# A gated delta-rule mixer with experts: groups of eight heads behind barriers, or one unrolled pipeline with the experts as a stage ahead

## The chip, the core and the metric

The kernel runs on one core of a Trainium2 chip. Its engines have a queue each and run by semaphores: TensorE (PE; PEld is its weight load), VectorE (DVE), ScalarE (ACT), GpSimd (POOL) and SyncE (SP), which here only issues transfers. The metric is the device time of the program in microseconds (us), as the median over runs; a profile is one further execution with its own span.

## What is computed

The input is 4 batches of 512 tokens of 256 features. They are normalised (`xn`); a recurrent mixer with 16 heads per batch and experts with a gate both read `xn`, and the output is `x + mixer * silu(experts)`.

```python
mixed = hidden_states @ W_qkv                      # [4,512,256] @ [256, 3*16*128]
xc = causal depthwise conv, 4 taps, over tokens; mixed = silu(xc)
q = _l2norm(q) * DK ** (-0.5); k = _l2norm(k)      # 16 heads of 128
beta = sigmoid(hidden_states @ W_b)
g = -exp(A_log) * softplus(hidden_states @ W_a + dt_bias)
def step(S, inp):                                  # per head, over 512 tokens
    S = S * exp(g_t)
    delta = (v_t - k_t @ S) * b_t
    S = S + outer(k_t, delta)
    o_t = q_t @ S
o = o * silu(hidden_states @ W_z)
o = o * rsqrt(mean(o * o) + EPS) * norm_weight
s = o.reshape(..) @ W_out                          # [4,512,2048] @ [2048,256]
# experts, x = xn: 8 of 176 hidden units with top-2 weights comb, one shared of 352
g = silu(x @ w_gate) * (x @ w_up)
routed = einsum('teh,ehd,te->td', g, w_down, comb)
shared = silu(x @ sw_gate) * (x @ sw_up) @ sw_down
out = x + s * silu(routed + shared)
```

## The kernel before

A head (64 of them: 4 batches by 16) has four chunks of 128 tokens, c = 0 to 3. The recurrence is done chunk by chunk: within a chunk it becomes the inverse of a triangular 128x128 matrix, across chunks a state of 128x128.

`front` (to about 69 us) normalises, transposes, makes gates and routing and writes what is needed by rows to DRAM. The mixer is then a sequence of nine blocks, each a call of `step_block` with heads in groups of eight (GH): the front half of one group (A) beside the back half of the group before (C). The first block has A only, the last C only; blocks 1 to 6 are one hardware loop (`nc.Fori`). Between blocks `clear()` puts two barriers over all engines around a `sem_clear`. A block has ten steps s of four chunks each. In step s, head a1 = s - 1 is projected (`project`, L509: three 128x512 tiles of six matmuls each, in three rounded passes: high weights by high tokens and the two cross terms) and convolved (`conv`, L929: three taps on VectorE), head a2 = s - 2 is transposed (`turn`, L518), its grams are made (`gram`, L535) and masked by decay (`blocks`, L963). The back half of head s has the state product (`state_in`, L597), `residual` (L974), `solve` (L611), the output products (L622, L624), the new state (L617, `state` L984/L988), `z` (L550, plain fp32, 16 records of 128x128) and the gate times output (L1070). The masked blocks of all eight heads stay in SBUF. After the steps come the norms and `W_out` of the eight heads (L722, L733) and the inverse of the 32x32 diagonal blocks of the group on VectorE (transposes L1084, products L1091, subtractions L1093); levels L563 to L591 on TensorE make 128x128 inverses from them.

The experts have 14 tiles of 128 hidden units. They are done for 256 tokens at a time (8 halves of a batch): 112 instances of `moe_tile`, in plain fp32 (L652 gate, L658 up, L662 a 0/1 matrix that gives each hidden unit its routing weight, L632 down), 28 in the first block and 14 in each loop turn; their weights (448 KB a tile) are loaded anew each time. ScalarE takes SiLU (L842), VectorE the products (L1001, L1004).

PSUM has eight banks: one for each of k, q and v projections, B_t for transposes and z, B_g for grams, B_c, B_o for the recurrence and B_l for levels. SyncE issues all transfers in one queue. GpSimd makes the low parts of the weights (L1140), and scales of k, v, q and output (L1134, L1117, L1146, L1152).

## Time and profile before

| | us |
|---|---|
| runs shown: median (lowest to highest) of 3 | 2013.25 (2007.91 to 2022.4) |
| profiled execution, span | 2015.5 |
| TensorE busy | 1702.1 (84%) |
| VectorE busy | 1301.3 (65%) |
| ScalarE busy | 923.8 (46%) |
| GpSimd busy | 413.2 (21%) |
| moved by DMA | 161.58 MB |

The parts of the span, as the timeline shows them: front to 69 us; first block with 28 expert tiles to 282; six turns of 230 us each to 1662; a block without experts to 1871; the last back half to 2015. A busy matmul is not one at full speed: the clock that TensorE was granted stands in a row and in a column of its own.

### The profile page before, as it was taken

What the parts mean: (1) busy time and instruction counts of PE and PEld (TensorE: products, weight loads), DVE (VectorE), ACT (ScalarE), POOL (GpSimd) and SP (SyncE); (2) the same over time, 40 slices, a digit from 0 to 9 for tenths busy, and PEclk for the clock granted to TensorE, in tenths of its full rate; (3) what the DMA queues carried; (4) which work ended last, traced back from release to release, by engine and by line L of the source; (5) the groups of instructions that cost most, each with busy time, mean ns of one, the idle gap of its engine ahead of it and who ended that gap; (6) DMA issues with size and microseconds to landing.
All of it is one profiled execution on the core that took longest, in us unless ns stands there. A gap on an engine that the chain in (4) does not pass through costs nothing. (4 is left out here: it accounts for less than half of the span.)

```text
span 2015.5 us, 33843 instructions
## 1 busy us (share of the span) xinstructions
PE 1702.1 (84%) x11620; PEld 1391.1 (69%) x11620; DVE 1301.3 (65%) x2665; ACT 923.8 (46%) x3146; POOL 413.2 (21%) x351
## 2 busy tenths in 40 slices
PE   4688869998799969999699969999599978984887
PEld 3366558866687758877588657877488667873676
DVE  6277746769377765768377674778477684779221
ACT  2255216751376315751277315762277414761332
POOL 0122012220132212311132202322123302322101
PEclk9999879999799979999699988999699987997688
DMA  4223332222232323223232223213232213210110
GB/s 162 73 92 102 92 100 91 66 80 83 81 116 59 96 76 111 65 65 100 65 113 80 85 84 106 69 52 112 70 112 64 92 62 95 65 53 21 53 33 11
DMA packets 113405, 161.58 MB, mean 80 GB/s; under 512 B 17632, under 2 KB 77072, under 8 KB 113176
## 3 DMA queue, kind: packets, MB, share of 16 engines
q1 hardware_dynamic: 113216, 159.21, 25.9%
q8 instruction: 100, 1.64, 0.3%
q14 instruction: 89, 0.73, 0.1%
HBM read 150.46 MB, written 10.81 MB: 80 GB/s over the span
## 5 line engine op out<-in xcount | busy, mean ns | idle before, releaser
L929 DVE SCALAR_TENSOR_TENSOR mix_ws<-bank,cw,mix_ws 128x511 f32<-128x511 f32 (+2 forms) x576 | 429.1, 745 | 19.3 <-ACT mix_ws L773 7.4
L1134 POOL TENSOR_TENSOR mix_KD<-mix_KD,mix_be 128x512 f32<-128x512 f32 x64 | 66.5, 1040 | 717.1 <-DVE mix_be L954 717.1
L836 ACT ACTIVATE mix_Dl<-bank 128x128 f32<-128x128 f32 x256 | 70.9, 277 | 288.3 <-PE bank L611 284.6
L509 PE MATMUL bank<-mix_XH,mix_WL 128*128 128x512 f32 x384 | 168.6, 439 | 0.0
L1117 POOL TENSOR_TENSOR mix_V<-mix_V,mix_kn 128x512 f32<-128x512 f32 x64 | 66.3, 1040 | 447.4 <-POOLq L1201 447.4
L762 ACT ACTIVATE mix_jk<-bank 128x128 f32<-128x128 f32 x512 | 134.3, 283 | 51.2 <-PE bank L518 51.2
L974 DVE SCALAR_TENSOR_TENSOR mix_R<-bank,mix_ng,mix_V 128x128 f32<-128x128 f32 x192 | 66.6, 347 | 135.5 <-PE bank L597 135.5
L509 PE MATMUL bank<-mix_XH,mix_WH 128*128 128x512 f32 x384 | 151.5, 395 | 0.0
L773 ACT ACTIVATE mix_ws<-bank,cw 128x512 f32<-128x512 f32 x192 | 131.6, 686 | 39.7 <-PE bank L509 26.7
L509 PE MATMUL bank<-mix_XL,mix_WH 128*128 128x512 f32 x384 | 149.8, 390 | 0.0
L988 DVE SCALAR_TENSOR_TENSOR mix_St<-mix_St,mix_GC,bank 128x128 f32<-128x128 f32 x128 | 44.4, 347 | 157.0 <-PE bank L617 157.0
L535 PE MATMUL bank<-mix_KQ 128*128 128x256 f32 x512 | 136.3, 390 | 9.8 <-DVE mix_BP L963 9.7
L652 PE MATMUL bank<-mix_xb,WM 128*128 128x256 f32 x448 | 128.1, 412 | 18.9 <-DMA mix_pair<-comb_rows 9.2
L1140 POOL TENSOR_TENSOR mix_WL<-W,mix_WH 128x768 fp32r<-128x768 f32 x64 | 116.4, 1819 | 128.2 <-ACT mix_WH L856 128.2
L550 PE MATMUL bank<-mix_Wz,mix_xb 128*128 128x128 f32 x1024 | 142.3, 299 | 0.0
L550 PEld LDWEIGHTS bank<-mix_Wz,mix_xb 128*128 128x128 f32 x1024 | 137.6, 216 | 0.0
L907 ACT ACTIVATE mix_SZ<-bank 128x512 f32<-128x512 f32 x64 | 38.2, 597 | 203.0 <-PE bank L722 203.0
L1001 DVE TENSOR_TENSOR mix_HT<-bank,mix_SG 128x256 f32<-128x256 f32 x112 | 47.5, 424 | 127.7 <-PE bank L662 60.8
L658 PE MATMUL bank<-mix_xb,WM 128*128 128x256 f32 x448 | 123.8, 401 | 7.3 <-DVE mix_HT L1004 5.3
L632 PE MATMUL bank<-WM,mix_HT 128*128 128x256 f32 x448 | 125.0, 404 | 2.4 <-DVE mix_HT L1001 2.4
L617 PE MATMUL bank<-mix_Dl,mix_KD 128*128 128x128 f32 x384 | 93.3, 328 | 36.8 <-ACT mix_Dl L836 36.8
L733 PE MATMUL bank<-mix_Wo,mix_SZ 128*128 128x256 f32 x512 | 123.4, 388 | 0.0
(164 smaller groups left out, 3923.9 us busy)
## 6 DMA issues: line engine op xcount, KB each, us to landing
WM<-in_moe_w SPq DMA_DIRECT2D x112, 448.0 KB, 3.3
W<-in_W_heads SPq DMA_DIRECT2D x64, 384.0 KB, 3.3
mix_EB<-eg_rows SPq DMA_DIRECT2D x64, 256.0 KB, 3.9
mix_CB<-cum_rows SPq DMA_DIRECT2D x64, 256.0 KB, 4.7
mix_Wz<-in_W_heads SPq DMA_DIRECT2D x64, 128.0 KB, 4.0
mix_Wo<-in_W_out SPq DMA_DIRECT2D x8, 1024.0 KB, 6.2
mix_xb<-xn_transposed SPq DMA_DIRECT2D x9, 512.0 KB, 6.3
mix_ws<-xn_transposed SPq DMA_DIRECT2D x8, 512.0 KB, 4.9
```

Source lines behind the costliest of these rows:

```text
L509: last = nc.tensor.matmul(bank[:], w[:, k, :], x[:, k, :], start=(i == 0), stop=(i == len(parts) - 1))
L535: last = nc.tensor.matmul(B_g[:, 256 * i:256 * i + 256], KQ[:, a, 0, chunk(c)], KQ[:, a, :, chunk(c)], start=True, stop=True)
L550: last = nc.tensor.matmul(B_t[:, chunk(c)], T["xb"][:, k, chunk(c)], T["Wz"][:, s % 2, k, :], start=(k == 0), stop=(k == KT_ - 1))
L617: nc.tensor.matmul(B_c[:, chunk(2)], KD[:, s, chunk(c)], T["Dl"][:, c % 2], start=True, stop=True).then_inc(S["ds"], 1)
L632: last = nc.tensor.matmul(B_o[:, DM * t:DM * t + DM], T["HT"][:, i % 2, chunk(t)], T["WM"][:, i % 3, 4 * P:6 * P], start=(i % NHT == 0 and ...
L652: last = nc.tensor.matmul(B_c[:, 0:TOKM], w[:, P * k:P * k + P], XM[:, k, tok], start=(k == 0), stop=(k == KT_ - 1))
L658: last = nc.tensor.matmul(B_l[:, 0:TOKM], w[:, P * (2 + k):P * (3 + k)], XM[:, k, tok], start=(k == 0), stop=(k == KT_ - 1))
L733: last = nc.tensor.matmul((B_k, B_q)[c // 2][:, DM * (c % 2):DM * (c % 2) + DM], T["YT"][:, (h - 1) % 2, chunk(c)], T["Wo"][:, h - 1, :], ...
L762: ins = nc.scalar.activation(T["jk"][:, i % 2], src[:, chunk(c)], ACT.Square, accum_out=out[:, c:c + 1])
L773: nc.scalar.activation(T["acc"][:, j], proj[j][:], ACT.Copy, scale=T["cw"][:, a % 2, NTAP * j + 3:NTAP * j + 4]).then_inc(S["t0"], 1)
L929: nc.vector.scalar_tensor_tensor(out=T["acc"][:, j, i:NTOK], in0=proj[j][:, 0:NTOK - i], scalar=T["cw"][:, a % 2, NTAP * j + 3 - i:NTAP * ...
L1140: nc.gpsimd.tensor_tensor(T["WL"][:, s % 2], T["W"][:], T["WH"][:, s % 2].bitcast(FP32), ALU.subtract).then_inc(S["wl"], 1)
```

## The change

- **Experts.** They are a stage of their own, class `Moe` in the block of `front`, ahead of the mixer. The weights stay in SBUF (`WH` high part, `WL` low part, each tile loaded and split once); tokens are split too. 56 instances of 14 tiles by 4 batches, 512 tokens wide. Each product is made in three rounded passes: gate 6 matmuls of 128x512, up 6, the routing matrix 1, down 12 of 128x256. The hidden tile is itself split: high part on ScalarE (`HH`), low part on GpSimd (`HL`).
- **Mixer.** One block, unrolled, t = 0 to 81, no barrier and no clearing of semaphores. In step t head t - 1 is projected, t - 2 turned and masked, t - 14 has its levels, t - 15 its recurrence, t - 16 its norm and t - 17 its output product, spread over the chunks (`y_out`).
- **Inverse.** Group g's is cut into twelve parts at the ends of c in steps 8g + 10 to 8g + 12 (`COLUMNS`). It works on a copy of the blocks with heads on partitions, which goes through DRAM: masked blocks are written per head (`spill`), read by four transfers per group (`blocks_in`), and the results go out and back (`blocks_out`, `blocks_back`, `first_levels`).
- **Storage.** Four tiles of a head (1 MB) are written to DRAM by `spill` and read back by `reload` some eleven steps later.
- **PSUM.** Two banks for projections, two for the output sums, one (B_t) for all transposes, grams and z.
- **Norms.** Square roots are now a power on GpSimd (128x4).

```diff
+        for n in range(NBATCH * NHT):
+            tb, i = divmod(n, NHT)
+            if tb == 0 and i + 2 < NHT:
+                self.split(act, i + 2)
+            if i == 2 and tb + 1 < NBATCH:
+                self.split_tokens(act, tb + 1)
+            act.wait_ge(S["mg"], n + 1)
+            if n >= 2:
+                act.wait_ge(S["hp"], n - 1)
+            nc.scalar.activation(self.SG[:, n % 2], self.PS[2 + n % 2][:], ACT.Silu).then_inc(S["sg"], 1)
+            if n:
+                rounded(n - 1)
+            if i == 1 and tb:
+                out(tb - 1)
...
+            pool.wait_ge(S["hh"], n + 1)
+            if n >= 2:
+                pool.wait_ge(S["md"], n - 1)
+            nc.gpsimd.tensor_tensor(self.HL[:, n % 2], self.H[:, n % 2], self.HH[:, n % 2].bitcast(FP32),
+                                    ALU.subtract).then_inc(S["hl"], 1)
...
+        def down(n):
+            tb, i = divmod(n, NHT)
+            pe.wait_ge(S["hl"], n + 1)
...
+            for c in range(NCH):
+                o = PS[c // 2][:, DM * (c % 2):DM * (c % 2) + DM]
+                for a, (h, w) in enumerate(((hl, wh), (hh, wl), (hh, wh))):
+                    last = nc.tensor.matmul(o, h[:, chunk(c)], w, start=(i == 0 and c % 2 == 0 and a == 0),
+                                            stop=(i == NHT - 1 and a == 2), skip_group_check=True)
+            last.then_inc(S["md"], 1)
...
+            project(PS[2 + n % 2], i, tb, 0).then_inc(S["mg"], 1)
+            if n >= 2:
+                pe.wait_ge(S["mh"], n - 1)
+            last = project(PS[4 + n % 2], i, tb, 2)
+            if i < NEXP_T:
+                last = nc.tensor.matmul(PS[6 + n % 2][:], self.SEL[0:SELR, i, :],
+                                        self.combT[:, NTOK * tb:NTOK * tb + NTOK], start=True, stop=True)
+            last.then_inc(S["mu"], 1)
+            if n:
+                down(n - 1)
+        down(NBATCH * NHT - 1)
+
...
+            def spill(a):
+                sp.wait_ge(S["bp"], NCH * (a + 1))
+                m = NCH * (a % RING)
+                sp.dma_start(D["masked"][m:m + NCH].rearrange("u p i -> p u i"), u_all(a)).then_inc(S["nd"], 16)
+                sp.wait_ge(S["kd"], a + 1)
+                sp.wait_ge(S["vs"], a + 1)
+                sp.wait_ge(S["qg"], a + 1)
+                sp.dma_start(D["spill"][a], BIG[:, stage(a, 0):stage(a, 0) + 4, :]).then_inc(S["sp"][a % 2], 16)
+
+            def reload(n):
+                sp.wait_ge(S["sp"][n % 2], 16 * (n // 2) + 16)
+                if n >= 2:
+                    sp.wait_ge(S["o"], NCH * (n - 1))
+                sp.dma_start(LD[:, n % 2], D["spill"][n]).then_inc(S["ld"][n % 2], 16)
+
+            def blocks_in(g):
+                sp.wait_ge(S["nd"], 16 * GH * (g + 1))
+                if g:
+                    sp.wait_ge(S["inv"], g)
+                h0 = GH * (g % 2)
+                for q in range(4):
+                    r = slice(BL * q, BL * q + BL)
+                    sp.dma_start(NB[r], D["masked"][NCH * h0:NCH * (h0 + GH), r, r]).then_inc(S["ni"], 16)
...
+            for t in range(LAST):
+                if live(t + 1):
+                    weights(t + 1)
+                if live(t - 1):
+                    decays(t - 1)
+                if live(t - 3):
+                    spill(t - 3)
+                if t % GH == 2 and t >= 10 and live(t - 10):
+                    blocks_in((t - 10) // GH)
+                if t % GH == 5 and live(t - 13):
+                    blocks_back((t - 13) // GH)
+                if live(t - 13):
+                    first_levels(t - 13)
+                n = t - 14
+                if live(n):
...
+                k, q = a % RING, stage(a, QG)
+                for c in (c0, c0 + 1):
+                    nc.tensor.matmul(B_t[:, 256 * (c % 2):256 * (c % 2) + 256], BIG[:, k, chunk(c)],
+                                     BIG[:, k:q + 1:q - k, chunk(c)], start=True, stop=True).then_inc(S["gr"], 1)
+
+            def z(n, g_before, y_before):
+                pe.wait_ge(S["wz"][n % 2], 16 * (n // 2) + 16)
+                pe.wait_ge(S["xb"], 16 * (n // NH) + 16)
+                if g_before is not None:
+                    pe.wait_ge(S["bp"], NCH * g_before + NCH)
+                elif y_before is not None:
+                    pe.wait_ge(S["yte"], y_before + 1)
+                if n:
+                    pe.wait_ge(S["zs"], n)
                 for c in range(NCH):
                     for k in range(KT_):
-                        last = nc.tensor.matmul(B_t[:, chunk(c)], T["xb"][:, k, chunk(c)],
-                                                T["Wz"][:, s % 2, k, :], start=(k == 0), stop=(k == KT_ - 1))
+                        last = nc.tensor.matmul(B_t[:, chunk(c)], xb[:, k, chunk(c)], WZ[:, n % 2, k, :],
+                                                start=(k == 0), stop=(k == KT_ - 1))
                 last.then_inc(S["z"], 1)
...
+            for t in range(LAST):
+                a1, a2, up, hc, yh = t - 1, t - 2, t - 14, t - 15, t - 17
+                def last_if(n):
+                    return n if live(n) else None
+
                 for c in range(NCH):
-                    if not has_c and c < len(own):
-                        moe_tile(own[c])
-                    if hc is not None and c:
+                    if live(hc) and c:
                         state_in(hc, c)
-
-                    if a1 is not None and c in (1, 2):
-                        project(a1, c, proj[c], ("pk", "pq", "pv")[c])
-                    if c == 3 and hc is not None:
-                        z(hc)
-                    if hc is not None:
+                    if live(a1) and c in (1, 2):
+                        project(a1, c)
+                    if c == 0 and live(yh - 1):
+                        y_out(yh - 1, 3)
+                    if c and live(yh):
+                        y_out(yh, c - 1)
+                    if c == 3 and live(hc):
+                        z(hc, last_if(a2), last_if(yh))
+                    if live(hc):
                         solve(hc, c)
-
-                    if a2 is not None:
+                    if live(a2):
                         if c == 0:
-                            turn_k(a2)
+                            turn_k(a2, last_if(hc - 1))
                         elif c == 1:
-                            turn(KQ[:, a2, 1, :], "tq", "kr", 5 * a2 + 5)
...
+            def masked(a, c):
+                dve.wait_ge(S["gr"], NCH * a + c // 2 * 2 + 2)
...
+            def invert(g, k):
+
+
+                flat = XT[:].rearrange("p j i -> p (j i)")
+                if k == 0:
+                    if g:
+                        dve.wait_ge(S["xd"], 32 * g)
+                    link(nc.vector.memset(flat, 0.0))
+                    link(nc.vector.memset(flat[:, 0:BL * BL:BL + 1], 1.0))
+                    dve.wait_ge(S["ni"], 64 * (g + 1))
+                for j in range(COLUMNS[k], COLUMNS[k + 1]):
+                    m = BL - 1 - j
+                    prod = TMP[:, 0:(j + 1) * m].rearrange("p (c i) -> p c i", i=m)
+                    link(nc.vector.tensor_tensor(prod, bc(NB[:, j:j + 1, j + 1:BL], [P, j + 1, m]),
+                                                 bc(XT[:, 0:j + 1, j:j + 1], [P, j + 1, m]), ALU.mult))
+                    ins = nc.vector.tensor_tensor(XT[:, 0:j + 1, j + 1:BL], XT[:, 0:j + 1, j + 1:BL], prod,
+                                                  ALU.subtract)
+                    if j < BL - 2:
+                        link(ins)
...
-        def clear():
-            nc.all_engine_barrier()
-            nc.sync.sem_clear(range(every[0], every[-1] + 1))
-            nc.all_engine_barrier()
-
-
-        step_block(nc, T, D, PS, S, 0, None, 0, 2)
-        clear()
-        with nc.Fori(1, GROUPS - 1) as g:
-            step_block(nc, T, D, PS, S, g, g - 1, g + 1, 1)
-            clear()
-        step_block(nc, T, D, PS, S, GROUPS - 1, GROUPS - 2, None, 0)
-        clear()
```

How the change moves instructions shows at three places. The first is TensorE at c = 3 of a step in the middle of the kernel, before: state product, z, solve, level, outputs.

```order
L597 MATMUL bank<-mix_St,mix_KQ 128x128 [waits x_s]
L550 MATMUL bank<-mix_Wz,mix_xb 128x128 [waits x_zs,x_ve,x_wz0]
L550 MATMUL bank<-mix_Wz,mix_xb 128x128 x7
L611 MATMUL bank<-mix_R,mix_BP 128x128 [waits x_r]
L591 MATMUL bank<-mix_BP,mix_pair 64x64 [waits x_lw2e]
L591 MATMUL bank<-mix_BP,mix_pair 64x64 x3
L622 MATMUL bank<-mix_St,mix_KQ 128x128 [waits x_d]
L624 MATMUL bank<-mix_Dl,mix_BP 128x128
```

The same place with the change. `L833` is the state product, `L867` an output product, `L790` z, `L846` solve, `L827` level, `L856` and `L858` outputs; `x_bp` counts masked blocks, `x_r` residuals.

```order
L776 MATMUL bank<-mix_big 128x256
L833 MATMUL bank<-mix_st,mix_big 128x128 [waits x_s]
L867 MATMUL bank<-mix_wo,mix_yt 128x256 [waits x_wos,x_yte]
L790 MATMUL bank<-mix_wz,mix_xb 128x128 [waits x_bp,x_zs,x_xb,x_wz1]
L790 MATMUL bank<-mix_wz,mix_xb 128x128 x7
L846 MATMUL bank<-mix_r,mix_big 128x128 [waits x_r]
L827 MATMUL bank<-mix_big,mix_ws 64x64 [waits x_lw2e]
L827 MATMUL bank<-mix_big,mix_ws 64x64 x3
L856 MATMUL bank<-mix_st,mix_ld 128x128 [waits x_d]
L858 MATMUL bank<-mix_dl,mix_ld 128x128
```

z has moved behind an output product, and it waits for `x_bp` too. It stands ahead of the solve in both.

The second is VectorE around c = 3. Before: the last masked blocks (L963) at the end of c = 2, then residual, three taps, gate times output.

```order
L963 SCALAR_TENSOR_TENSOR mix_BP<-bank,mix_bb,mix_ws 128x256 [waits x_o,x_gr]
L963 SCALAR_TENSOR_TENSOR mix_BP<-bank,mix_bb,mix_ws 128x256
L974 SCALAR_TENSOR_TENSOR mix_R<-bank,mix_ng,mix_V 128x128 [waits x_dl,x_ks]
L929 SCALAR_TENSOR_TENSOR mix_ws<-bank,cw,mix_ws 128x511 [waits x_t0]
L929 SCALAR_TENSOR_TENSOR mix_ws<-bank,cw,mix_ws 128x510 [waits x_tap]
L929 SCALAR_TENSOR_TENSOR mix_ws<-bank,cw,mix_ws 128x509 [waits x_tap]
L1070 TENSOR_TENSOR mix_OG<-bank,mix_SZ 128x512 [waits x_zs,x_o]
```

With the change (`L1103` residual, `L1065` taps, `L1093` masked blocks, `L1132` norm, `L1126` gate times output):

```order
L1103 SCALAR_TENSOR_TENSOR mix_r<-bank,ncum,mix_ld 128x128 [waits x_dl,x_ks]
L1065 SCALAR_TENSOR_TENSOR mix_acc<-bank,mix_cw,mix_acc 128x511 [waits x_t0]
L1065 SCALAR_TENSOR_TENSOR mix_acc<-bank,mix_cw,mix_acc 128x510 [waits x_tap]
L1065 SCALAR_TENSOR_TENSOR mix_acc<-bank,mix_cw,mix_acc 128x509 [waits x_tap]
L1093 SCALAR_TENSOR_TENSOR mix_big<-bank,mix_bb,mix_e 128x2x128 [waits x_gr] x2
L1132 SCALAR_TENSOR_TENSOR mix_rs<-mix_sso,mix_eq 128x4 [waits x_pz,x_so]
L1126 TENSOR_TENSOR mix_og<-bank,mix_sz 128x512 [waits x_yt,x_zs,x_o]
```

The masked blocks now stand behind the three taps of c = 3.

The third is TensorE in a tile of the experts' stage: up product (`L205`) of tile n, then down (`L219`) of tile n - 1.

```order
L205 MATMUL bank<-moe_xh,moe_wl 128x512 [waits m_mh]
L205 MATMUL bank<-moe_xl,moe_wh 128x512
L205 MATMUL bank<-moe_xh,moe_wh 128x512
L205 MATMUL bank<-moe_xh,moe_wl 128x512
L205 MATMUL bank<-moe_xl,moe_wh 128x512
L205 MATMUL bank<-moe_xh,moe_wh 128x512
L219 MATMUL bank<-moe_wh,moe_hl 128x256 [waits m_hl]
L219 MATMUL bank<-moe_wl,moe_hh 128x256
L219 MATMUL bank<-moe_wh,moe_hh 128x256
L219 MATMUL bank<-moe_wh,moe_hl 128x256
```

ScalarE there: SiLU of tile n (`L142`, waits for the gate product, `m_mg`) ahead of the rounding of tile n - 1 (`L131`).

```order
L142 ACTIVATE moe_sg<-bank 128x512 [waits m_hp,m_mg]
L131 ACTIVATE moe_hh<-moe_h 128x512 [waits m_md,m_mh]
L142 ACTIVATE moe_sg<-bank 128x512 [waits m_hp,m_mg]
```

Before, down of a tile followed directly behind its routing product and used the unsplit fp32 hidden.

```order
L652 MATMUL bank<-mix_xb,WM 128x256 [waits x_sg,x_wm2]
L652 MATMUL bank<-mix_xb,WM 128x256
L658 MATMUL bank<-mix_xb,WM 128x256 [waits x_mh]
L658 MATMUL bank<-mix_xb,WM 128x256
L662 MATMUL bank<-mix_pair,WM 128x256
L632 MATMUL bank<-WM,mix_HT 128x256 [waits x_mh]
L632 MATMUL bank<-WM,mix_HT 128x256
```

In its place stand more, wider instructions, and down is one tile late.

## Rows read from the trace of the kernel before

**Rows 1.** The page: busy us, share of the span, instructions; clock by slice.

```profile
PE 1702.1 (84%) x11620; PEld 1391.1 (69%) x11620; DVE 1301.3 (65%) x2665; ACT 923.8 (46%) x3146; POOL 413.2 (21%) x351
...
PEclk9999879999799979999699988999699987997688
```

**Rows 2.** Windows by stage: stretch, length, busy us by engine; clock, DMA share, GB/s.

```profile
0.00:69.00 69.00, 26.79 (x116) 22.14 (x116) 42.00 (x82) 18.57 (x33) 2.71 (x15) 1.00 0.36 123
512.00:742.00 230.00, 203.11 (x1438) 167.63 (x1438) 156.93 (x323) 112.80 (x389) 51.36 (x42) 0.92 0.28 84
549.60:646.70 97.10, 94.91 (x809) 80.99 (x808) 74.22 (x158) 71.33 (x264) 28.57 (x22) 1.00 0.32 95
1871.00:2015.00 144.00, 117.30 (x888) 97.55 (x888) 26.69 (x67) 43.67 (x164) 15.04 (x15) 0.80 0.10 30
```

**Rows 3.** Timeline of a step: start us, us, engine, line; and of the last block.

```profile
568.07 0.39 PE L509 MATMUL bank<-mix_XL,mix_WH 128*128 128x512 f32 x1
...
568.30 0.40 PE L509 MATMUL bank<-mix_XH,mix_WH 128*128 128x512 f32 x1
...
571.05 0.60 PE L518 MATMUL bank<-ident,mix_KQ 128*128 128x128 f32 x4
...
571.49 1.03 PE L535 MATMUL bank<-mix_KQ 128*128 128x256 f32 x4
...
572.35 0.39 PE L617 MATMUL bank<-mix_Dl,mix_KD 128*128 128x128 f32 x2
...
1995.30 1.89 PE L733 MATMUL bank<-mix_Wo,mix_SZ 128*128 128x256 f32 x8
```

**Rows 4.** Timeline of the same step, c = 3: VectorE, ScalarE, and one issue.

```profile
565.77 0.55 SPq L70 DMA_DIRECT2D W<-in_W_heads  x1
...
571.25 0.28 ACT L836 ACTIVATE mix_Dl<-bank 128x128 f32<-128x128 f32 x1 [0.39 <-PE bank L611]
...
578.54 0.87 DVE L963 SCALAR_TENSOR_TENSOR mix_BP<-bank,mix_bb,mix_ws 128x256 f32<-128x256 f32 x2
...
579.33 0.35 DVE L974 SCALAR_TENSOR_TENSOR mix_R<-bank,mix_ng,mix_V 128x128 f32<-128x128 f32 x1
...
579.59 2.31 DVE L929 SCALAR_TENSOR_TENSOR mix_ws<-bank,cw,mix_ws 128x511 f32<-128x511 f32 x3
```

**Rows 5.** Timeline around a gap of TensorE, the same tile elsewhere, and a window.

```profile
98.59 1.04 PE L652 MATMUL bank<-mix_xb,WM 128*128 128x256 f32 x4
...
434.35 0.66 PE L518 MATMUL bank<-ident,mix_KQ 128*128 128x128 f32 x4 [2.88 <-ACT mix_KQ L786]
...
434.84 1.73 PE L652 MATMUL bank<-mix_xb,WM 128*128 128x256 f32 x4
...
435.02:438.40 3.38, 3.38 (x9) 2.23 (x9) 0.78 (x2) 2.15 (x11) 0.00 (x0) 0.50 0.00 0
```

**Rows 6.** Groups of VectorE in an inverse: count, busy us, mean ns, idle before.

```profile
L1093 DVE TENSOR_TENSOR mix_ws<-mix_ws 128x31 f32<-128x31 f32 (+15 forms) x31 | 10.7, 344 | 1.1
L1091 DVE TENSOR_TENSOR mix_ws<-mix_ws 128x31 f32<-128x31 f32 (+15 forms) x31 | 10.6, 341 | 0.9
L1087 DVE MEMSET mix_ws<- 128x1024 f32 x1 | 0.9, 912 | 0.3 <-DVE mix_ws L1084 0.3
```

**Rows 7.** Groups by shape, whole span: SiLU, rounding and low part at 128x512.

```profile
L907 ACT ACTIVATE mix_SZ<-bank 128x512 f32<-128x512 f32 x64 | 38.2, 597 | 203.0 <-PE bank L722 203.0
...
L1129 POOL TENSOR_TENSOR mix_XL<-mix_ws,mix_XH 128x512 fp32r<-128x512 f32 x16 | 19.9, 1263 | 108.1 <-ACT mix_XH L866 108.1
...
L866 ACT ACTIVATE mix_XH<-mix_ws 128x512 fp32r<-128x512 f32 x16 | 9.2, 621 | 4.9 <-DMA mix_ws<-xn_transposed 4.8
```

**Rows 8.** DMA issues: count, KB each, median us from issue to landing.

```profile
mix_Wo<-in_W_out SPq DMA_DIRECT2D x8, 1024.0 KB, 6.2
...
gate_scratch<-mix_OG SPq DMA_DIRECT2D x8, 256.0 KB, 2.1
```

**Rows 9.** Line L1070 in the last block: count, durations, first and last start.

```profile
L1070 DVE TENSOR_TENSOR mix_OG<-bank,mix_SZ x8: 691/691/692, 1889.1 to 1984.2; 128x512 f32<-128x512 f32 x8
```

1311 lines of the change are left out of this document (632 added, 679 removed), and 8 rows, old and new, of the table S.

## The prediction

> **What bounds the kernel now.** I read the page's busy shares first: TensorE has 1702.1 of 2015.5 us, VectorE 1301.3 [rows 1]. The clock row shows levels below full speed in most slices, so a share is not yet work. The windows by stage [rows 2] split this. From 549.6 to 646.7, six whole head steps of one group, TensorE is busy 94.91 of 97.10 us at clock 1.00: a step is 16.2 us and is bound by what TensorE issues. VectorE has 12.4 us of it, GpSimd 4.8. A whole group (512 to 742) takes 230 us: the steps without experts, those with 14 expert tiles, fill, inverse, drain and barriers. Before them lie 69 us of front and the first group, behind them the last two blocks.
>
> The timeline inside a step [rows 3] gives issue prices from start to start: 0.23 us for a 128x512 rounded matmul (568.07 to 568.30); four records of 128x256 fp32 from 571.49 to 572.35, 0.215 each (a plain fp32 matmul leaves two records); four records of 128x128 from 571.05 to 571.49, 0.11 each.
>
> **The change, part by part.**
>
> *Steady step.* All work of a head now stands in every step. Added on TensorE: four output matmuls, 4 x 2 records x 0.216 = 1.73 (they stood in the group's end before, [rows 3], last row), and one transposing of the head's output, four records, 0.44. 16.2 + 1.73 + 0.44 = 18.35 us.
>
> *The new wait.* In c = 3 the z matmuls wait for the last two masked blocks of another head, since grams and z now share one bank; in the order they stand ahead of the last solve. VectorE makes these blocks behind the residual and three taps. The residual waits for the state product before z. From that product's start: 0.39 to its end (as for the like one at 572.35 in [rows 3]), residual 0.35, taps 2.31, blocks 0.87 [rows 4], together 3.92, with handing over 4.0. TensorE has only 0.22 + 0.43 (its issue and one output product) to lay over it: 3.35 us of idle time. Behind z are queued solve, level, output and, through them, the next step. In the kernel before, z had its own bank and TensorE worked during these 2.31 us. Small waits that a step has now fall into this gap: (97.10 - 94.91) / 6 = 0.37 us of idle time, and about as much in which a matmul's modelled end hides a handing over; I take 0.7 off. 18.35 + 3.35 - 0.7 = 21.0 us.
>
> *The clock.* In the group loop a wait of 2.88 us on TensorE is followed by a stretch of 3.4 us in which the granted clock is 0.50, its 1.2 GHz level, and the same four matmuls take 1.73 us instead of 1.04 [rows 5]. A gap of 3.35 us once per step is longer than that one, so I expect a like stretch behind each. Not all in it is matmul issue, so I take 1.4 us (bounds 0, and 1.7, half of 3.4). 22.4 us a step. Full steps are t = 15 to 65, 51 of them: 1142 us.
> The Trainium skill, TensorE: Matmul & The Clock Gate, section HAM oscillation — how this bites in real kernels, says that waits between bursts throttle the engine again on every repeat. The trace agrees for the gap of 2.88 us; no row of before has such a gap in every step. By that rule the term stays 1.4; without it, the rival below.
>
> *Inverse.* It was between steps; now it is split over three steps of eight, at the end of each c, on VectorE. The products and subtractions take 10.6 + 10.7 us with gaps of 2.0, the memset 0.9 [rows 6]; with 1.0 for a copy, which the memset bounds, 25.2 us per group. VectorE idles some 22.4 - 12.4 = 10 us in a step, but its order is fixed: a piece of 2.1 us at the end of c delays the next residual when VectorE is late already. I take 9 us per group (bounds 0 and 25). Its input now goes through DRAM: masked blocks are written per head, and read back in four transfers of 1024 runs of 128 bytes, issued on SyncE's queue behind weights, decays, and a spill that waits for GpSimd's last product. A 256 KB write lands in 2.1 us, one issue takes 0.55 on the queue [rows 4, 8]; with the waits ahead of it and its short runs I get about 10.7 us into the step against 4 when VectorE asks, so 6.5 us with everything on VectorE stopped (bounds 0 and 15). (9 + 6.5) x 6 groups that stand in full steps = 93. Full part 1235.
>
> *Fill and drain.* Steps with only the front half of a head (t = 2 to 14): TensorE's projections (18 x 0.23), turns and grams and VectorE's taps; ten at 12.7 (bounds 9.7, VectorE's own work, and 16.2), three with an inverse at 19, and 6 for its input: 190. Start of the mixer: 19. Drain: before, the steps of the last block were 13.6 us ((1984.2 - 1889.1) / 7 [rows 9]); with output inside 14.0 each, 13 x 14.0 + 19 + 7 for the last inverse = 208, and 13 for the last results. The barriers, `sem_clear` and the refilling between blocks go; their price is in the 230 us groups that this sum does not use.
>
> *Experts.* Before: 112 tiles, each some 18 records of 0.216 to 0.24, about 4 us, inside the blocks ([rows 5]: four in 0.88 us). Now 56 tiles of 512 tokens ahead of the mixer, in rounded passes: TensorE issues 12 x 0.23 + 0.22 + 12 x 0.12 = 4.4 us a tile. But the order ties it in a chain: ScalarE takes SiLU of tile n, which waits for its gate product, before it rounds the hidden of n - 1; then GpSimd makes the low part, then TensorE may start down(n - 1). Gate 1.55, SiLU 0.6, rounding 0.62, low part 1.26 (a 128x512 rounded subtraction) [rows 7] and handing over make 4.2, against 2 x 1.4 + 0.2 of cover; then down, 12 x 0.12 = 1.45: 5.65 us a tile, 316 and 7 at the end, 323. Bounds: 248 (TensorE alone) and 380 (if a rounded 128x256 pass costs the 0.216 of a record of fp32).
>
> *Front.* 69 us [rows 2], 70.5 with the weights' first split.
>
> *Spill.* 1 MB out and 1 MB in per head, where before ran 161.58 MB in all. Its cover is the step: a 1 MB load took 6.2 us from issue to landing [rows 8] of 22. Costed at nothing; if that cover is gone it is the second rival.
>
> **Sum**: 70.5 + 323 + 19 + 190 + 1235 + 208 + 13 = 2059 us of span, against the profile's 2015.5; the median of the runs shown is 2.3 lower than the span, so 2057.
>
> **The rivals.**
> 1. *Faster: the clock does not fall, and the inverse lies in VectorE's idle time.* For it: with 3.35 us idle a step on TensorE, VectorE has 9 us idle; [rows 5] show only gaps between groups, not short gaps among busy stretches. Against: six of six such gaps of 2.9 us lowered the clock. It decides if the z wait is below some 2.5 us. Then 51 x 1.4 = 71 and about 54 of the 93 go: 1934 us. If the z wait fell away too, 51 x 3.35 more would go, to 1763; nothing in the order speaks for that.
> 2. *Slower: SyncE's single queue and the landing of transfers become the bound.* Per step some nine issues, three with waits for other engines (spill for GpSimd, reload for the spill of a slot, blocks for the head before) stand in one queue, and DMA traffic per head rises from 2.5 to some 3.5 MB, with writes of 512 byte and reads of 128 byte runs. For it: the weights of head t + 1 are issued first and can hide; the reload at t - 14 is wanted one step later. If each full step lost 1.8 us more, 92 in all: 2150 us. It decides when issues and waits on SyncE pass 22 us a step. Against: DMA share was 0.32 in the full steps [rows 2].
> 3. *VectorE and GpSimd keep each other out.* In before, GpSimd never worked while the scan or the inverse's products (two inputs in SBUF) ran, so no row shows what they do to each other. Now GpSimd has about 6 us of work in each step (4.8 by [rows 2] plus 1.04 for the output's product), also in the inverse's steps. Whenever the two meet, one waits out the other: 18 us of GpSimd's work in an inverse's three steps (66 us) meet its 21 us of products for 18 x 21 / 66 = 5.7 us a group, 8 x 5.7 = 46 in all: 2103 us.
> The Trainium skill, SBUF — State Buffer, section SBUF: two separate sides, states this rule: a VectorE operation with two SBUF inputs and a GpSimd operation exclude each other for a whole instruction. No row of before tests it.
>
> **Chances.** Forecast 0.40 (own range 1990 to 2120: the experts' 250 to 380 us and the inverse's 0 to 40 a group are not likely to sit at one end together), rival 1 0.27, rival 2 0.21, rival 3 0.12. The range reaches from the faster rival to the slower one: 1930 to 2170. About 1% (20 us) is what a measurement of this kernel can tell from no change. Below 1993 lies rival 1 with nearly all its chance, less a little for a z wait that partly counts: 0.27. Within 1993 to 2033 the low half of the forecast: 0.14. Above: 0.59.
>
> **What would show it.** z wait: the group of z matmuls (`L790`) with idle time of 3 to 3.5 us before each, released by VectorE's masked blocks. Clock: a clock row of 0.8 to 0.9 in every slice of the mixer; if 1.0 throughout, rival 1. Full steps of 22.4 us in a window without an inverse. Inverse: VectorE's first product of each group idle 6 us until the DMA of blocks. Experts: a stage of 323 us, with `L219` released by GpSimd. Rival 2 shows as TensorE or ScalarE waiting for the reload or the weights, rival 3 as GpSimd operations of 1.5 us and more while the inverse runs. The forecast is wrong at its root if z's wait is under 1 us, or if the first group (t = 2 to 14) has steps over 16 us.

## The result, and the profile after

The changed kernel takes 2156.78 us as the median of 4 runs (2150.09 to 2158.37), the kernel before 2014.14 in the runs made beside it: a ratio of 1.071, 95% interval 1.0675 to 1.0745. It is slower by 143 us. The forecast was slower by 44 us (2057). The direction was right, and so were the wait ahead of z and the fall of the clock behind it; the size of the change was not. The profiled execution has a span of 2148.3 us.

The page of the changed kernel (against [rows 1]): TensorE is busy for less time than before, and the clock row stands at 8 and 9 in nearly every slice of the mixer.

```profile
PE 1673.9 (78%) x11488; PEld 1385.2 (64%) x11488; DVE 1172.0 (55%) x2528; ACT 925.6 (43%) x3139; POOL 657.5 (31%) x615
...
PEclk9999999888778879988988998889888987898899
```

Windows by stage (against [rows 2]): stretch, length, busy us by engine, clock, DMA share, GB/s. They are front, experts, filling of the pipeline (to step t = 15), the 51 full steps, drain.

```profile
0.00:70.60 70.60, 26.88 (x116) 22.58 (x117) 45.24 (x84) 20.52 (x41) 7.25 (x18) 1.00 0.29 97
70.60:388.00 317.40, 269.55 (x1388) 211.28 (x1388) 69.14 (x100) 81.08 (x148) 100.12 (x74) 1.00 0.06 19
388.00:633.00 245.00, 141.47 (x591) 106.90 (x592) 169.58 (x323) 110.30 (x348) 89.83 (x85) 0.79 0.46 146
633.00:1941.00 1308.00, 1066.37 (x7887) 904.73 (x7887) 819.70 (x1827) 643.49 (x2331) 430.99 (x410) 0.87 0.49 154
1941.00:2148.00 207.00, 169.60 (x1508) 139.71 (x1508) 68.31 (x194) 70.19 (x278) 29.28 (x29) 0.90 0.35 106
```

| part of the span | forecast | measured | difference |
|---|---|---|---|
| front | 70.5 | 70.6 | 0 |
| experts | 323 | 317.4 | -6 |
| start and filling (19 + 190) | 209 | 245 | +36 |
| 51 full steps | 1235 | 1308 | +73 |
| drain and last results (208 + 13) | 221 | 207 | -14 |
| sum | 2058.5 | 2148 | +90 |

What TensorE waits for in the changed kernel (us in total, times, longest):

```profile
PE bank L790 <- DVE mix_big L1093: 169.2, 51, 4.3
PE bank L846 <- DVE mix_r L1103: 79.1, 34, 7.8
PE bank L219 <- POOL moe_hl L195: 47.2, 55, 1.2
PE bank L736 <- DVE mix_big L1093: 46.4, 12, 9.9
```

z (`L790`) waits 51 times for VectorE's masked blocks, 169.2 / 51 = 3.32 us each; 3.35 was forecast. The timeline of one such place, against [rows 4]: from the state product (`L833`) it goes through residual, three taps and masked blocks to z.

```profile
1239.76 0.38 PE L833 MATMUL bank<-mix_st,mix_big 128*128 128x128 f32 x2
...
1239.98 0.60 PE L867 MATMUL bank<-mix_wo,mix_yt 128*128 128x256 f32 x2
...
1240.18 0.35 DVE L1103 SCALAR_TENSOR_TENSOR mix_r<-bank,ncum,mix_ld 128x128 f32<-128x128 f32 x1 [1.33 <-PE bank L833]
1240.45 2.31 DVE L1065 SCALAR_TENSOR_TENSOR mix_acc<-bank,mix_cw,mix_acc 128x511 f32<-128x511 f32 x3
...
1242.68 0.87 DVE L1093 SCALAR_TENSOR_TENSOR mix_big<-bank,mix_bb,mix_e 128x256 f32<-128x256 f32 x2
...
1243.80 0.46 PE L790 MATMUL bank<-mix_wz,mix_xb 128*128 128x128 f32 x2 [3.22 <-DVE mix_big L1093]
```

The clock behind these waits, in windows of the changed kernel: first 3.5 us behind one wait, then three whole steps without an inverse, each with a wait of 3.2 us.

```profile
1220.50:1224.00 3.50, 3.46 (x17) 3.49 (x18) 0.00 (x0) 0.00 (x0) 3.20 (x3) 0.54 0.56 186
1220.50:1243.80 23.30, 20.01 (x156) 17.33 (x157) 12.77 (x28) 12.61 (x46) 8.39 (x9) 0.93 0.57 183
1267.00:1288.60 21.60, 18.39 (x156) 15.66 (x156) 12.78 (x28) 12.61 (x46) 8.30 (x9) 1.00 0.49 168
1298.80:1323.50 24.70, 21.45 (x158) 18.29 (x157) 13.41 (x29) 12.81 (x47) 8.38 (x8) 0.86 0.47 156
```

Behind the first wait the granted clock is 0.54. A step at clock 1.00 takes 21.6 us, at 0.93 it takes 23.3 and at 0.86 24.7. Such a wait does not always lower the clock, and the fall is not always of one length. Over the 31 full steps without an inverse (counted from one gate times output to the next, `L1126`) the mean is 23.6 us at a mean granted clock of 0.91; the three steps with an inverse take 33.3 + 26.4 + 29.2 = 88.9 us in the mean.

### The profile page after: what moved, and what is told of

It is laid out like the page before. It is cut to its first block and busy times, and to the rows that moved or that the text cites. A ratio compares the mean times of both kernels' runs of the same rounds, so it can differ in the third digit from the quotient of the medians.

```text
span 2148.3 us, 33640 instructions
## 1 busy us (share of the span) xinstructions
PE 1673.9 (78%) x11488; PEld 1385.2 (64%) x11488; DVE 1172.0 (55%) x2528; ACT 925.6 (43%) x3139; POOL 657.5 (31%) x615
## 5 line engine op out<-in xcount | busy, mean ns | idle before, releaser
L1065 DVE SCALAR_TENSOR_TENSOR mix_acc<-bank,mix_cw,mix_acc 128x511 f32<-128x511 f32 (+2 forms) x576 | 428.6, 745 | 86.6 <-ACT mix_acc L942 76.3
L790 PE MATMUL bank<-mix_wz,mix_xb 128*128 128x128 f32 x1024 | 186.8, 358 | 169.2 <-DVE mix_big L1093 169.2
L790 PEld LDWEIGHTS bank<-mix_wz,mix_xb 128*128 128x128 f32 x1024 | 174.5, 264 | 190.0 <-issue 189.1
L1232 POOL TENSOR_TENSOR mix_wl<-mix_w,mix_wh 128x768 fp32r<-128x768 f32 x64 | 117.2, 1831 | 496.7 <-ACT mix_wh L935 496.7
L730 PE MATMUL bank<-mix_xh,mix_wl 128*128 128x512 f32 x384 | 179.0, 466 | 23.6 <-POOL mix_wl L1232 14.5
L1126 DVE TENSOR_TENSOR mix_og<-bank,mix_sz 128x512 f32<-128x512 f32 x64 | 44.2, 691 | 253.3 <-PE bank L858 253.0
L776 PE MATMUL bank<-mix_big 128*128 128x256 f32 x512 | 152.2, 421 | 26.6 <-ACTq L970 16.9
L867 PE MATMUL bank<-mix_wo,mix_yt 128*128 128x256 f32 x512 | 165.9, 410 | 7.7 <-ACT mix_yt L1023 7.7
L730 PE MATMUL bank<-mix_xl,mix_wh 128*128 128x512 f32 x384 | 160.3, 417 | 0.0
L730 PE MATMUL bank<-mix_xh,mix_wh 128*128 128x512 f32 x384 | 160.0, 417 | 0.0
L846 PE MATMUL bank<-mix_r,mix_big 128*128 128x128 f32 x384 | 91.9, 327 | 79.2 <-DVE mix_r L1103 79.1
L942 ACT ACTIVATE mix_acc<-bank,mix_cw 128x512 f32<-128x512 f32 x192 | 131.4, 685 | 33.4 <-PE bank L730 21.9
L846 PEld LDWEIGHTS bank<-mix_r,mix_big 128*128 128x128 f32 x384 | 76.4, 227 | 103.3 <-DVE mix_r L1103 98.8
L1161 DVE TENSOR_TENSOR mix_tmp<-mix_nb,mix_xt 128x31 f32<-128x31 f32 (+15 forms) x248 | 107.6, 434 | 57.4 <-DMA mix_nb<-masked_scratch 52.1
L1103 DVE SCALAR_TENSOR_TENSOR mix_r<-bank,ncum,mix_ld 128x128 f32<-128x128 f32 x192 | 67.0, 349 | 128.9 <-PE bank L833 127.2
L142 ACT ACTIVATE moe_sg<-bank 128x512 f32<-128x512 f32 x56 | 33.5, 598 | 232.1 <-PE bank L205 232.1
```

The costliest lines, as they stand in the source:

```text
L730: last = nc.tensor.matmul(PJ[m % 2][:], w[:, a % 2, k, j, :], v[:, x, k, :], start=(i == 0), stop=(i == len(parts) - 1))
L776: nc.tensor.matmul(B_t[:, 256 * (c % 2):256 * (c % 2) + 256], BIG[:, k, chunk(c)], BIG[:, k:q + 1:q - k, chunk(c)], start=True, stop=True) ...
L790: last = nc.tensor.matmul(B_t[:, chunk(c)], xb[:, k, chunk(c)], WZ[:, n % 2, k, :], start=(k == 0), stop=(k == KT_ - 1))
L846: nc.tensor.matmul(B_c[:, chunk(0)], u_of(n, c), rhs, start=True, stop=True).then_inc(S["dl"], 1)
L867: nc.tensor.matmul(B_y[c // 2][:, DM * (c % 2):DM * (c % 2) + DM], YT[:, n % 2, chunk(c)], WO[:, n % 3, :], start=(h == 0 and c % 2 == 0), ...
L942: nc.scalar.activation(ACC[:, j], PJ[m % 2][:], ACT.Copy, scale=CW[:, a % 4, NTAP * j + 3:NTAP * j + 4]).then_inc(S["t0"], 1)
```

## Experiments

All times are medians, and each run was made beside runs of the kernel before, whose medians lay between 2014.1 and 2017.8 us. "Gained" and "lost" are against the changed kernel's 2156.8 us where nothing else is said.

**The masked blocks ahead of residual and taps.**

```diff
                 for c in range(NCH):
+                    if live(a2) and c == 3:
+                        masked(a2, 2)
+                        masked(a2, 3)
                     if live(hc) and c:
                         residual(hc, c)
...
-                        if c == 3:
-                            masked(a2, 2)
-                            masked(a2, 3)
```

> VectorE makes the last two masked blocks at the head of c = 3, ahead of the residual and the three taps; nothing else is changed. Theory (z waits for these blocks, 3.3 us a step, and the clock falls behind the wait): the idle time ahead of the z matmuls falls from 3.3 to about 0.4 us, the clock row of the mixer goes from 0.87 to near 1.00, a full step without an inverse from 23.4 to about 18.8 us; 51 x (2.8 + 1.9) = 240 us and about 20 in the fill: near 1900 us. Rival (the wait only moves: taps, SiLU and the transpose of v come 0.9 us later and TensorE waits there): less than 100 us gained, over 2055 us, with a new wait of 2 us or more in each step.

Measured: 1994.9 us, ratio to the kernel before 0.991 (0.988 to 0.995). Waits of TensorE, and a window over a step without an inverse:

```profile
PE bank L846 <- DVE mix_r L1103: 118.1, 40, 11.4
...
PE bank L790 <- DVE mix_big L1093: 38.4, 49, 1.8
...
1172.80:1191.70 18.90, 18.38 (x156) 15.66 (x156) 13.94 (x30) 12.61 (x46) 9.30 (x8) 1.00 0.59 190
```

The wait ahead of z is 0.5 us in a plain step (one without an inverse). Such a step takes 18.9 us at clock 1.00 (18.8 expected), 19.6 in the mean, and 162 us are gained: with this one place in VectorE's order changed, the kernel is no longer slower than the one before. The total missed its number by 95 us, mostly because only the plain steps became short. An inverse's three steps still take 85 us (33.7 + 23.5 + 27.8) against 88.9 in the changed kernel: there the residual is late and TensorE waits for it at `L846` instead, once 11.4 us. So z's wait had covered part of the inverse's work, and that part shows once the wait is gone.

**The gap filled with work.**

```diff
+                    if c == 3 and live(hc) and live(a2):
+                        for _ in range(13):
+                            nc.tensor.matmul(B_o[:, chunk(3)], ident[:], ident[:], start=True, stop=True)
                     if c == 3 and live(hc):
                         z(hc, last_if(a2), last_if(yh))
```

> The changed kernel with 13 matmuls of 128x128 (about 2.9 us) that nobody reads, put on TensorE in front of z in each full step, where it waits 3.3 us now. z cannot start earlier, so only what the idle time does to the clock is taken away. Theory (the clock falls because of the gap): the granted clock of the mixer rises from 0.87 to 0.97 or more, steps of 23 to 24.7 us go to about 21.6 us, the length that steps at clock 1.00 have: 51 x 1.9 = about 95 us gained, 2060 us. Rival (the clock does not hang on this gap): no gain, 2157 us or a little more.

Measured: 2065.23 us. In the timeline the matmuls added are `L887`; z starts 0.32 us behind their end, where it would have started anyway.

```profile
PEclk9999999888779999998999999899999999998999
...
1207.50 3.06 PE L887 MATMUL bank<-ident 128*128 128x128 f32 x26
1210.88 2.02 PE L790 MATMUL bank<-mix_wz,mix_xb 128*128 128x128 f32 x16 [0.32 <-DVE mix_big L1096]
```

TensorE does more and the kernel is 92 us faster; plain steps take 21.5 us in the mean, at clock 1.00, in place of 23.6, and an inverse's three steps 86.3 in place of 88.9. The clock behind the gap costs 92 / 51 = 1.8 us a step (2.1 in a plain one, 0.9 in one with an inverse), and it hangs on the gap.

**The same wait put into the kernel before.**

```diff
                 if has_a and s >= 2:
                     pe.wait_ge(S["ve"], s - 1)
+                    pe.wait_ge(S["bp"], 4 * (s - 2) + 4)
...
-                        if c == 2:
+                        if c == 3:
                             blocks(a2, 1)
```

> The kernel before with one thing of the change alone: the last two masked blocks of a head are made behind the three taps of c = 3, and z waits for them too; all else as before. 42 steps have z beside such a head. Theory (this wait, and the clock behind it, is the larger part of what the changed kernel loses in a step): 3.4 us of idle time ahead of z in these steps and 1.9 us for the clock: 42 x 5.3 = 223 us, near 2235 us. Rival (the wait is worth what it is long, the clock stays, or other work of before covers it): 2014 + 42 x 3.4 = 2157 us or less.

Measured: 2266.85 us, 251 more than the kernel before. The wait ahead of z (here `L551`) and the clock row of this run:

```profile
PE bank L551 <- DVE mix_BP L964: 153.7, 42, 3.7
...
PEclk9999878797998978798787979889787997788578
```

3.66 us each in 42 steps, 154 us; the other 97 us, 2.3 a step, come with the clock row, which has no long stretches of 9 any more. No run takes the clock out of this one, so that the 97 us are all the clock's is not shown. The rival (2157 or less) is out.

**The inverse's wait one chunk later.**

```diff
-COLUMNS = (0, 3, 5, 7, 9, 11, 13, 15, 17, 20, 23, 26, BL - 1)
+COLUMNS = (0, 0, 5, 7, 9, 11, 13, 15, 17, 20, 23, 26, BL - 1)
...
                     link(nc.vector.memset(flat, 0.0))
                     link(nc.vector.memset(flat[:, 0:BL * BL:BL + 1], 1.0))
+                if k == 1:
                     dve.wait_ge(S["ni"], 64 * (g + 1))
```

> The inverse's first part does only its memsets; its wait for the blocks read back from DRAM and columns 0 to 4 stand in the second part, one chunk later. Theory (VectorE, and all behind it, stands still for 5.5 to 6.5 us per group for this transfer): the 52 us of idle time in front of the first product go to under 8, and the kernel gains 35 to 50 us: 2110 to 2120 us. Rival (the step is bound elsewhere while VectorE waits, or the wait comes back one chunk later): under 10 us gained.

Measured: 2127.1 us, 30 gained of 35 to 50. The group of the first products, in the changed kernel and in this one (the last column is idle time before and its releaser):

```profile
L1161 DVE TENSOR_TENSOR mix_tmp<-mix_nb,mix_xt 128x31 f32<-128x31 f32 (+15 forms) x248 | 107.6, 434 | 57.4 <-DMA mix_nb<-masked_scratch 52.1
```

```profile
L1162 DVE TENSOR_TENSOR mix_tmp<-mix_nb,mix_xt 128x31 f32<-128x31 f32 (+15 forms) x248 | 108.6, 438 | 15.3 <-DMA mix_nb<-masked_scratch 9.8
```

The wait for the DMA fell from 52.1 to 9.8 us, and the kernel got 70% of that.

**GpSimd's work made small.** The scalings' operands were cut, the two powers became products, and SiLU's input was scaled; the two main places of the edit:

```diff
-                return nc.gpsimd.tensor_tensor(wide(buf), wide(buf), bc(factor[:, :, None], [P, NCH, P]), ALU.mult)
+                return nc.gpsimd.tensor_tensor(wide(buf)[:, :, 0:1], wide(buf)[:, :, 0:1],
+                                               bc(factor[:, :, None], [P, NCH, 1]), ALU.mult)
...
-                nc.scalar.activation(out, ACC[:, j], ACT.Silu).then_inc(S["si"], 1)
+                nc.scalar.activation(out, ACC[:, j], ACT.Silu, scale=1e-3).then_inc(S["si"], 1)
```

> Leaves out and changes part of the computation: GpSimd scales only one element of each 128 of k, v and the output and 4 of 512 of q, the two powers are products, and SiLU takes its input times 0.001 so that all numbers stay finite; all waits and signals stay. GpSimd has about 5.5 us less work in each step. Theory (VectorE's operations with two inputs in SBUF and GpSimd's exclude each other): the products and subtractions of the inverse fall from 26.0 to about 21.5 us per group (means of 434 and 404 ns to about 345), and the changed kernel gains 35 to 60 us: 2095 to 2120 us. Rival (their length has another cause, such as DMA traffic in SBUF): their means stay over 400 ns and the time within 1%.

Measured: 2095.36 us, 61 gained (a little over the range). Products and subtractions in this run:

```profile
L1161 DVE TENSOR_TENSOR mix_tmp<-mix_nb,mix_xt 128x31 f32<-128x31 f32 (+15 forms) x248 | 85.6, 345 | 38.7 <-DMA mix_nb<-masked_scratch 33.5
...
L1163 DVE TENSOR_TENSOR mix_xt<-mix_xt,mix_tmp 128x31 f32<-128x31 f32 (+15 forms) x248 | 86.4, 349 | 8.7 <-DVE mix_tmp L1161 0.2
```

172.0 us in all, 21.5 per group, as expected; in the changed kernel it was 107.6 + 100.1. Their mean is near that of [rows 6]. One meeting in the changed kernel's timeline shows why:

```profile
1362.24 1.04 POOL L1223 TENSOR_TENSOR mix_big<-mix_big,mix_be 128x512 f32<-128x512 f32 x1
1362.28 1.27 DVE L1161 TENSOR_TENSOR mix_tmp<-mix_nb,mix_xt 128x240 f32<-128x240 f32 x1
...
1363.58 0.41 DVE L1163 TENSOR_TENSOR mix_xt<-mix_xt,mix_tmp 128x240 f32<-128x240 f32 x1
```

The product takes 1.27 us, to just behind the end of GpSimd's 1.04 us operation; the subtraction behind it, of the same size, takes 0.41. The Trainium skill, SBUF — State Buffer, section SBUF: two separate sides, states this exclusion; the trace agrees. If each microsecond of VectorE comes out in full, 35.7 of the 61 us are shorter operations and 18.6 less waiting for the blocks (33.5 instead of 52.1), since SyncE waits for GpSimd too; 7 stay unassigned.

**The experts' order.**

```diff
+            if n:
+                rounded(n - 1)
             act.wait_ge(S["mg"], n + 1)
...
             nc.scalar.activation(self.SG[:, n % 2], self.PS[2 + n % 2][:], ACT.Silu).then_inc(S["sg"], 1)
-            if n:
-                rounded(n - 1)
```

> Only the experts' stage is changed: ScalarE rounds the hidden tile n - 1 ahead of SiLU of tile n, not behind it. Theory (a tile takes 5.65 us since down(n - 1) waits for SiLU(n), rounding and GpSimd's low part in a row): the wait of 1.0 us per tile ahead of down goes, a tile takes what TensorE issues, 4.45 us, the stage 250 to 260 us instead of 318, the kernel 2090 to 2097 us. Rival (GpSimd's or ScalarE's own work is the bound): the stage stays over 300 us.

Measured: 2100.33 us, 56 gained. The stage as a window of that run:

```profile
70.60:334.00 263.40, 261.77 (x1376) 210.66 (x1376) 69.16 (x100) 86.60 (x146) 101.24 (x74) 1.00 0.07 22
```

It ends after 263 us instead of 317, with TensorE busy throughout: a tile takes 4.7 us, 0.2 more than the issue sum, and the time of the kernel lies 3 us over the range. SiLU, rounding and low part in a row were the bound.

**The three edits together.** No new edit.

> Three edits together: masked blocks at the head of c = 3 (alone 1995 us), the inverse's wait one chunk later (alone 2127 us), rounding ahead of SiLU in the experts' stage. In the run with the first alone the step in which the inverse begins took 33 us and TensorE stood still for 11 us in it. Theory (that step's excess over 24 us is the wait for blocks from DRAM, now without cover): 9 us in each of 8 groups and 60 us of the experts come on top: near 1865 us. Rival (VectorE's own work is late already and takes the wait's place): the step stays over 30 us, and the kernel is at 1920 us or more.

Measured: 1912.65 us, ratio 0.950 (0.945 to 0.955): neither number, and nearer to the rival's. The step in which the inverse begins took 29.8 us. The first products again:

```profile
L1162 DVE TENSOR_TENSOR mix_tmp<-mix_nb,mix_xt 128x31 f32<-128x31 f32 (+15 forms) x248 | 107.4, 433 | 44.5 <-DMA mix_nb<-masked_scratch 39.0
```

With short steps the wait for the blocks is back, 39.0 us or 4.9 per group, so the theory's cause was not taken away and this run does not decide between the two. It made the wait one chunk later a poor cure and led to the last two runs.

**Other places for the inverse's columns.** First most columns at the end of c = 3:

```diff
-COLUMNS = (0, 0, 5, 7, 9, 11, 13, 15, 17, 20, 23, 26, BL - 1)
+COLUMNS = (0, 0, 3, 5, 11, 12, 13, 14, 20, 21, 22, 24, BL - 1)
```

> The three edits, and the inverse's columns dealt out anew: 6 or 7 columns at the end of c = 3, where VectorE idles some 5 us for the output product, and one or two at the end of the other chunks. Theory (the inverse costs what its parts at the end of c = 1 and 2 delay the next residual, not its sum): an inverse's three steps take 3 x 21 instead of 3 x 26 us; 10 to 15 us in each of 8 groups under the run with three edits alone: near 1770 us. Rival (VectorE's sum of work in these steps, 66 us, is the bound wherever it stands): no more than 3 us per group, over 1840 us.

Measured: 1945.4 us, 33 more than the run with three edits. What TensorE waits for ahead of a head's first output product (`L858`) from 560 to 1800 us, in the run with three edits and in this one:

```profile
PE bank L858 <- DVE mix_og L1126: 19.0, 8, 3.3
```

```profile
PE bank L858 <- DVE mix_og L1126: 79.0, 19, 5.0
```

This product writes the bank that VectorE's gate times output of the head before reads, and that now stands behind six or seven columns: 60 us more of waiting. The wait for the residual (`L846`) falls from 91.3 to 59.8 us. The balance, 28.5 us, is most of the 33. Then the product of gate and output ahead of the inverse's part, with the first and with the second dealing out:

```diff
+                    if c == 3 and live(hc):
+                        gated(hc)
                     if 0 <= g < GROUPS and part < 3:
                         invert(g, NCH * part + c)
-                if live(hc):
-                    gated(hc)
```

> The run with three edits, and in it the product of gate and output stands ahead of the inverse's part at the end of c = 3. In the run with three edits the inverse's three steps take 29.5 + 24 + 28.5 us against 3 x 18.9 of steps without one; TensorE stands up to 3.3 us for that product in them. Theory (what the parts delay is priced by what is queued behind them): 2 to 4 us in each of 8 groups, near 1890 us. Rival (VectorE has 20 to 26 us of work in each of these steps and is the bound): no change within 1% of 1913 us.

> The same with the columns dealt out so that most stand at the end of c = 3 (alone, with the product of gate and output behind them, this was 1945 us against 1913). Theory (that loss came from the product of gate and output standing behind 5 us of columns): the loss turns round, 1880 us or less. Rival (VectorE has no 5 us of idle time at the end of c = 3, so whatever stands there delays the next step's state and residual as much as elsewhere): 1900 to 1945 us.

Measured: 1958.17 and 1991.95 us. I expected a gain or nothing from the first and put the second at 1945 or less; both lost some 46 us against the same dealing out with the old order. The product of gate and output in the run with three edits and in the first of these (idle time before it last):

```profile
L1126 DVE TENSOR_TENSOR mix_og<-bank,mix_sz 128x512 f32<-128x512 f32 x64 | 44.2, 691 | 82.4 <-PE bank L858 82.0
```

```profile
L1126 DVE TENSOR_TENSOR mix_og<-bank,mix_sz 128x512 f32<-128x512 f32 x64 | 44.3, 692 | 118.7 <-PE bank L858 118.7
```

VectorE idles 36 us more here: the columns had stood in the time in which it waits for TensorE's last output product, and now they come behind that wait. In the run with three edits VectorE is idle only some 2 us in the second and third step of an inverse (of 24 and 28), so idle time put into its order there makes the steps longer. The wait at `L858` is gone, and in its place TensorE waits 42.4 us for VectorE's new state ahead of the state product, and 120.2 us with the second dealing out. So the columns at the end of c = 3 are paid either in front of the product of gate and output or behind it.

**The inverse's columns left out.**

```diff
-                for j in range(COLUMNS[k], COLUMNS[k + 1]):
+                for j in range(30, 31 if k == len(COLUMNS) - 2 else 30):
```

> Leaves out part of the computation: of the inverse's 31 columns only the last is done; memsets, the wait for the blocks, the copy and all transfers stay. It prices the inverse in the changed kernel, where its three steps take 34 + 26.5 + 29.5 us against 3 x 23.4. Theory (20 us per group, of which 6.5 are the wait for DRAM, the columns the rest): the later two of these steps fall to 23.4 us, the first to 29 to 30, and the kernel gains 8 x 14 = 110 us: near 2047 us. Rival (the columns hide in VectorE's idle time and these steps are long for another reason, the transfers): under 50 us gained.

Measured: 2037.85 us, 119 gained, about 15 per group; the later two steps fall to 22.6 and 23.9 us, the first, with the wait for DRAM still in it, to 30.6. The theory's sizes hold, and the rival is out.

**Place in SyncE's queue.**

```diff
-            def spill(a):
+            def write_masked(a):
                 sp.wait_ge(S["bp"], NCH * (a + 1))
...
+            def spill(a):
+                if a % GH != GH - 1:
+                    write_masked(a)
...
             for t in range(LAST):
+                if t % GH == 2 and t >= 10 and live(t - 10):
+                    write_masked(t - 3)
+                    blocks_in((t - 10) // GH)
                 if live(t + 1):
                     weights(t + 1)
...
-                if t % GH == 2 and t >= 10 and live(t - 10):
-                    blocks_in((t - 10) // GH)
```

The changed kernel's timeline at such a place: last masked blocks made, GpSimd's q product, decays, the write of the blocks, their four reads, VectorE's first product.

```profile
1310.75 0.86 DVE L1093 SCALAR_TENSOR_TENSOR mix_big<-bank,mix_bb,mix_e 128x256 f32<-128x256 f32 x2
...
1313.84 1.26 POOL L1255 TENSOR_TENSOR mix_big<-mix_big,mix_cb 128x512 f32<-128x512 f32 x1
...
1315.19 0.33 SPq L610 DMA_DIRECT2D mix_eb<-eg_rows_scratch  x1
...
1316.04 0.43 SPq L616 DMA_DIRECT2D masked_scratch<-mix_big  x1
...
1321.09 3.91 SPq L635 DMA_DIRECT2D mix_nb<-masked_scratch  x4
...
1327.73 0.19 DVE L1161 TENSOR_TENSOR mix_tmp<-mix_nb,mix_xt 128x31 f32<-128x31 f32 x1 [5.54 <-DMA mix_nb<-masked_scratch]
```

> The changed kernel (2157 us) with that change of SyncE's queue alone. There VectorE stood 6.2 us per group for the blocks, which were made at 1311.6, written from 1316.0 and asked for at 1322.2 in one group of the trace. Theory (place in the queue): read by about 1321, so the wait falls under 1 us: 40 to 55 us gained, near 2110 us. Rival (the transfers): under 15 us gained, 2140 us or more.

> The run with three edits (1913 us), and on SyncE's queue the write of the group's last masked blocks and the four reads for the inverse stand ahead of the step's weights and decays, once per group. In the run with three edits VectorE still stood 5.6 us per group for these blocks: the write was issued 8 us after the blocks were made, behind decays that wait for GpSimd's last product. Theory (the wait is the place in the queue, not the transfer): it goes to under 1 us per group and the first step of an inverse from 30 to 24 us: 45 to 55 us, near 1862 us. Rival (the reads of 128 byte runs take that long themselves): 4 us and more of waiting stay, no more than 15 us gained.

Measured: 2105.63 us for the changed kernel with this edit alone (51 gained), and 1870.02 us with the three edits (43 less than without it, of 45 to 55 expected), ratio 0.928 (0.926 to 0.929). In the changed kernel's timeline the blocks were ready at 1311.6, their write waited until 1316.0 behind decays, which wait for GpSimd. The transfers have the same sizes in these runs, so it was the place in the queue. First products of the run with this edit alone (52.1 us of waiting in the changed kernel):

```profile
L1166 DVE TENSOR_TENSOR mix_tmp<-mix_nb,mix_xt 128x31 f32<-128x31 f32 (+15 forms) x248 | 111.0, 448 | 13.6 <-DMA mix_nb<-masked_scratch 8.2
```

Page and first products of the run at 1870:

```profile
PE 1594.2 (85%) x11488; PEld 1309.9 (70%) x11488; DVE 1224.2 (66%) x2528; ACT 922.4 (49%) x3139; POOL 692.4 (37%) x615
...
PEclk9999999898769989988998899999989988988899
...
L1167 DVE TENSOR_TENSOR mix_tmp<-mix_nb,mix_xt 128x31 f32<-128x31 f32 (+15 forms) x248 | 111.6, 450 | 5.5
```

No wait for a DMA stands before the products any more, and the first step of an inverse takes 23.6 us in place of 29.8. This version is faster than both kernels: it takes 7% less than the kernel before.

## Why the prediction was wrong in size

The step that failed is the length of a full step, 22.4 us in the forecast: steps without an inverse took 23.6 us, and over 51 full steps that is 61 of the 90 us that the sum lacked. The filling lacked 36 us more. The wait itself, its cause and the clock behind it were told rightly; two terms of the sum were too small.

- **z's wait (3.35 us): right**, 3.32 over all 51 and 3.2 in plain steps. The run with the blocks first and the one with the wait put into the kernel before show it as the cause.
- **Experts 323 us: right** (317), with the chain as told; the waits of the down product for GpSimd are in the rows above (`L219`). **Drain 221: near** (207).
- **The clock term, 1.4 us a step: too small.** The filler run gives 1.8 over all steps, and plain steps of 23.6 against 21.6 give 2.0. I had counted one stretch at half clock per wait and only part of it as matmul issue; steps at a clock of 0.86 to 0.88 took up to 24.9 us.
- **The plain part, 21.0 us: too small.** At clock 1.00 it was 21.6. TensorE is busy 18.39 us in the window of such a step, where my numbers give 94.91 / 6 + 1.73 + 0.44 = 18.0. Of the 0.7 us taken off, the small waits did go into the one gap (3.25 us idle in the whole step); the other half, time that a matmul's modelled end hides, did not show.
- **"(9 + 6.5) x 6" for the inverse: near**, 88.9 - 3 x 23.6 = 18.1 us per group in place of 15.5, 16 us in all. The 6.5 us for the blocks was measured as 52.1 / 8 = 6.5. What was missing is the exclusion of VectorE and GpSimd (35.7 / 8 = 4.5 us per group). The columns with it cost 11.9 us per group (88.9 against 77.1 with the columns left out), so that some 7.4 are left for the 9.
- **Filling, "ten at 12.7": too small.** These ten steps took 14.6 us in the mean, start 24.5 in place of 19, the inverse's three 72.3 in place of 63: with 3 us at the end, 36 us. There, too, the masked blocks behind three taps are late: with the blocks first, eight of these steps alternate between 12.8 and 14.4 us, 13.6 in the mean against 14.4 in the changed kernel. That is 0.8 of the 1.9 us that a step lacked. I had added VectorE's and TensorE's work, not this chain, and no term for the clock, which was 0.79 in the filling; no run prices that, and what else makes up the rest stays open.
- **Spill and reload at nothing: right.** TensorE waited for a reload twice, 3.5 us in all.
- **The cases were set as exclusive.** Rival 3 (GpSimd against VectorE, 46 us) came true on top of the forecast, not in its place: 35.7 us of longer operations, in a run that gained 61. Rival 2 came true for one transfer only, and by its place in the queue, not by its landing. Such cases are terms of one sum; each that adds time moves the likeliest time up. Rival 1 is out: the clock fell.
- The error of 90 us in a span of 2148 is 4%, but the change is a difference of two large sums, 44 forecast against 143. It should have been checked against what one whole group costs before and after: eight steps of 22.4 us, the inverse's 15.5 and a group's share of the experts, 40, are 235 us against 230 of [rows 2]; 1.2 us more a step makes that 245.
